# Graph attention on one core: drains moved ahead of a mask, one store of x + h turned into a DRAM copy, the first loads and turned pairs reordered

### Which function is being tuned?

```python
h = maximum(layernorm(x), 0)               # x: 8192 x 256, f32
hw = h @ W                                 # W: 256 x 256
s1, s2 = hw @ a[:256, 0], hw @ a[256:, 0]
e = leaky_relu(s1[:, None] + s2[None, :], negative_slope=0.01)
e = where(adj > 0, e, -9e15)               # adj: 8192 x 8192, int32
out = x + hw + softmax(e, axis=1) @ h
```

### What was edited?

In the blocks, `take_out` of the block before stands ahead of the mask of step 3, not behind it, and the denominators are made at step 7. In the setup, x + hW is stored once, into the output; the copy in the DRAM tensor is made by eight transfers from DRAM to DRAM of 1 MB each during the first block. The loads of `a` and W come right behind the first group of x, in this order, and the other groups are asked for once the first has landed. ScalarE copies the first turned pairs ahead of the second square root and of the first high part, and TensorE turns the first pair without a wait for the extended W. The scratch of the products with `a` moves to another buffer.

```diff
--- before.py
+++ after.py
@@ -105,7 +105,9 @@
         drained = acc[:, :, :].rearrange("p t f -> p (t f)").rearrange("p (c f) -> p c f", f=FQ)
         fold = tmp[:, :, :].rearrange("p s t -> p (s t)")
         ring_f = ring[:, :, :].bitcast(F32)
-        xh_dram = nc.dram_tensor("x_plus_hw", [N, F], F32, kind="Internal").ap().rearrange("(t p) f -> p t f", p=P)
+        xh_kept_dram = nc.dram_tensor("x_plus_hw", [N, F], F32, kind="Internal").ap()
+        xh_dram = xh_kept_dram.rearrange("(t p) f -> p t f", p=P)
+        xh_from, xh_to = (v.rearrange("(b p t) f -> b p (t f)", b=NB, p=P) for v in (out, xh_kept_dram))
 
         W0, S0 = NACC, NACC + IH
         sum_psum = psum[:, S0:S0 + IH, :].rearrange("p s i -> p (s i)")
@@ -117,7 +119,7 @@
         last_node_t = [early_p_lo[:, LS - 1, 0:2 * F], early_p_lo[:, LS - 1, 2 * F:4 * F]]
         last_s = psum[:, 0, 2 * P:2 * P + 2 * G].rearrange("p (k o) -> p k o", o=2)
         a_row = r_buf[:, 1, 0:2 * F].rearrange("p (s f) -> p s f", s=2)
-        products = r_buf[:, 0, :].rearrange("p (n f) -> p n f", f=F)
+        products = early_p_lo[:, 0, :].rearrange("p (n f) -> p n f", f=F)
         r_turned = r_buf[0:T, 1, 0:P]
         r_cols = tmp[:, 1, :]
         mean_diff, squares, square_diff = (nrm[:, n, :] for n in range(3))
@@ -139,6 +141,7 @@
 
         x_loaded = [sem(f"x_loaded{s}") for s in range(XS)]
         xh_stored = [sem(f"xh_stored{s}") for s in range(XS)]
+        xh_kept = sem("xh_kept")
         weights_loaded = sem("weights_loaded")
         ident_ready = sem("ident_ready")
         ones_ready = sem("ones_ready")
@@ -246,11 +249,12 @@
                 sp.dma_start(x_sb[:, bass.ts(g, G), :], x_t[:, bass.ts(g, G), :]).then_inc(x_loaded[s], 16)
 
             load_x(0, 0)
+            sp.dma_start(a_row, a.rearrange("(s n) o -> (s n o)", s=2).partition_broadcast(P)
+                         .rearrange("p (s n) -> p s n", s=2)).then_inc(weights_loaded, 16)
             for q in range(NQ):
                 sp.dma_start(wx[q * SQ:(q + 1) * SQ, :, 0:F], w.rearrange("(q k b) n -> q b k n", k=KF, b=SQ)[q])\
                     .then_inc(weights_loaded, 16)
-            sp.dma_start(a_row, a.rearrange("(s n) o -> (s n o)", s=2).partition_broadcast(P)
-                         .rearrange("p (s n) -> p s n", s=2)).then_inc(weights_loaded, 16)
+            sp.wait_ge(x_loaded[0], 16)
             for s in range(1, XS):
                 load_x(s, s)
             with sp.Fori(1, NI) as i:
@@ -269,7 +273,6 @@
 
                 sp.wait_ge(h_used, 2 + (g + 1) * PG)
                 sp.dma_start(out_t[:, bass.ts(g, G), :], xh[s]).then_inc(xh_stored[s], 16)
-                sp.dma_start(xh_dram[:, bass.ts(g, G), :], xh[s]).then_inc(xh_stored[s], 16)
 
             with sp.Fori(0, NI - 1) as i:
                 for s in range(XS):
@@ -284,12 +287,18 @@
                 if u == U // 2 - 1:
                     store_xh(NG - 1, XS - 1)
                 for s in (2 * u - (U - XS), 2 * u + 1 - (U - XS)):
-                    sp.wait_ge(xh_stored[s], 32 * NI)
+                    sp.wait_ge(xh_stored[s], 16 * NI)
                 load_adj(u, u)
 
             def load_row(b, slot):
                 row = r_dram.rearrange("t p -> (t p)")[bass.ts(b, IB)]
                 sp.dma_start(r_buf[:, slot, :], row.partition_broadcast(P)).then_inc(row_loaded[slot], 16)
+
+            def keep_xh(n):
+
+                for s in range(XS):
+                    sp.wait_ge(xh_stored[s], 16 * NI)
+                sp.dma_start(xh_to[bass.ds(n, 1), :, :], xh_from[bass.ds(n, 1), :, :]).then_inc(xh_kept, 16)
 
             def block_of_rows(b, slot, first=False, last=False):
                 if not first:
@@ -306,6 +315,10 @@
                 with sp.Fori(1, Q) as q:
                     for u in range(U // 2):
                         refill_at(b, q, u)
+                        if first and u == 1:
+                            keep_xh(q)
+                if first:
+                    keep_xh(0)
 
             def refill_at(b, q, u):
                 n = b * T + q * U + 2 * u
@@ -321,6 +334,7 @@
 
             sp.wait_ge(p_lo_ready, NB * T + 2 - U)
             sp.wait_ge(sum_done, NB * T + 2 - U)
+            sp.wait_ge(xh_kept, 16 * NB)
             sp.dma_start(out_tail, xh_dram[:, bass.ts(NB - 1, TB), :]).then_inc(tail_loaded, 16)
 
             for half in range(2):
@@ -401,6 +415,7 @@
 
             def add_out(b, q):
 
+                pool.wait_ge(xh_kept, 16 * NB)
                 pool.wait_ge(scaled, (b + 1) * NC)
                 pool.dma_start(out_squares[q][:, bass.ts(b, NC), :], drained[q * SQ:(q + 1) * SQ, :, :],
                                accum_op=ALU.add).then_inc(acc_stored, 16)
@@ -428,7 +443,7 @@
             block_of_rows(0, first=True)
 
             for s in range(XS):
-                pool.wait_ge(xh_stored[s], 32 * NI)
+                pool.wait_ge(xh_stored[s], 16 * NI)
             with pool.Fori(1, NB) as b:
                 block_of_rows(b)
 
@@ -475,14 +490,12 @@
                 to = last_node_t if last else node_t
                 nc.scalar.activation(to[pair], psum[:, pair, :], ACT.Copy).then_inc(node_t_ready, 1)
 
-            def group(g, s, ahead=3, free=True, first=False):
+            def group(g, s, ahead=3, free=True):
 
                 copy_turned(g, 0, ahead == 0)
                 if ahead >= 1:
                     nodes(g + 1, (s + 1) % XS, free)
                 copy_turned(g, 1, ahead == 0)
-                if first:
-                    root(2, 2)
                 if ahead >= 3:
                     root(g + 3, s + 3)
                 if ahead >= 1:
@@ -490,12 +503,16 @@
 
             root(0, 0)
             nodes(0, 0, False)
+            copy_turned(0, 0)
             root(1, 1)
+            copy_turned(0, 1)
+            nodes(1, 1, False)
             high_node(0, 0)
-
-            act.wait_ge(wx_ready, KF * 2)
-            for s in range(XS):
-                group(s, s, free=(s + 1 >= XS), first=(s == 0))
+            root(2, 2)
+            root(3, 3)
+            high_node(1, 1)
+            for s in range(1, XS):
+                group(s, s, free=(s + 1 >= XS))
             with act.Fori(1, NI - 1) as i:
                 for s in range(XS):
                     group(i * XS + s, s)
@@ -720,7 +737,7 @@
             def take_last_h(pair):
 
                 if pair == 0:
-                    dve.wait_ge(xh_stored[XS - 1], 32 * (NI - 1))
+                    dve.wait_ge(xh_stored[XS - 1], 16 * (NI - 1))
                 dve.wait_ge(last_h_ready, pair + 1)
                 nc.vector.tensor_tensor(xh[XS - 1][:, PG * pair:PG * (pair + 1), :],
                                         psum[:, 2 + pair, :].rearrange("p (k f) -> p k f", f=F),
@@ -731,9 +748,9 @@
                 group(s, s, loaded=32)
             with dve.Fori(1, NI - 1) as i:
                 for s in range(XS):
-                    group(i * XS + s, s, 32 * i, 16 * (i + 2))
+                    group(i * XS + s, s, 16 * i, 16 * (i + 2))
             for s in range(XS - 1):
-                group((NI - 1) * XS + s, s, 32 * (NI - 1), ahead=XS - 1 - s)
+                group((NI - 1) * XS + s, s, 16 * (NI - 1), ahead=XS - 1 - s)
             dve.wait_ge(last_s_ready, 1)
             nc.vector.tensor_copy(s_cols[:, T - G:T, :], last_s).then_inc(s_ready, 1)
             dve.wait_ge(s_ready, (NG - 1) * PG + 1)
@@ -831,7 +848,6 @@
                     nc.vector.transpose(turned_squares(bank), psum[:, bank, :]).then_inc(acc_free, 1)
                     if bank == 1:
                         take_sums(b)
-                denominators(b)
 
             def last_denominators(b, bank):
 
@@ -849,12 +865,12 @@
             def block_of_rows(b, first):
                 for k in range(U):
                     n = b * T + k
+                    if k == 3 and not first:
+                        take_out(b - 1)
                     if first and k == 0:
                         first_masked()
                     else:
                         masked(n, k, k, 16 * (b * Q + 1))
-                    if k == 3 and not first:
-                        take_out(b - 1)
                     if k > 0:
                         if k == 1:
                             start_sum(b, 0)
@@ -865,6 +881,8 @@
                         turn_sums(b - 1)
                     if k == 1 and not first:
                         partial_sums(b - 1)
+                    if k == U - 1 and not first:
+                        denominators(b - 1)
                     if first and k >= U - NQ:
                         q = k - (U - NQ)
                         dve.wait_ge(ident_ready, 2)
@@ -992,7 +1010,6 @@
         @block.tensor
         def _(pe):
             pe.wait_ge(ident_ready, 2)
-            pe.wait_ge(wx_ready, KF * 2)
 
             def turn_pair(g, s, pair):
 
@@ -1014,6 +1031,7 @@
                 last.then_inc(h_ready, 1)
 
             turn_pair(0, 0, 0)
+            pe.wait_ge(wx_ready, KF * 2)
```

### What did one profiled run look like?

The page is one execution under the profiler, slowest core; times in us unless marked ns, Lnnn a source line. Parts: engine busy times, 40 slices in busy tenths (PEclk is TensorE's granted clock), DMA queues, the critical chain, the costliest instruction groups (busy, mean ns, idle before and its releaser), DMA issues.

```text
span 1504.7 us, 25716 instructions
## 1 busy us (share of the span) xinstructions
PE 1478.6 (98%) x6603; PEld 1222.8 (81%) x6603; DVE 1406.8 (93%) x1950; ACT 1373.3 (91%) x1899; POOL 1308.7 (87%) x568
## 2 busy tenths in 40 slices
PE   6999999999999999999999999999999999999998
PEld 5878888888888888888888888888888888888886
DVE  7879999999999999999999999999999999999996
ACT  7989988899889998899989998899998999899984
POOL 2569988889989899898998899898998989988995
PEclk9999999999999999999999999999999999999999
DMA  9885655555855577555765568555675557655682
GB/s 325 278 292 198 214 191 191 200 196 198 218 188 202 191 205 210 205 198 191 200 208 196 195 199 219 187 203 191 201 211 207 195 195 200 210 178 195 200 218 85
DMA packets 127741, 307.83 MB, mean 205 GB/s; under 512 B 34240, under 2 KB 61120, under 8 KB 127696
## 3 DMA queue, kind: packets, MB, share of 16 engines
q1 hardware_dynamic: 98544, 299.91, 57.9%
q0 software_dynamic: 29152, 7.37, 5.8%
HBM read 282.07 MB, written 25.20 MB: 204 GB/s over the span
## 4 chain that ended last, share of the span: by engine, by line
PE 88%; DVE 4%; issue 3%; DMA 2%; ACT 2%; SPq 0%; DVEq 0%; POOL 0%; ACTq 0%
PE psum L1084 28%; PE psum L1078 28%; PE psum L1080 28%; PE psum L1012 2%; DVE ring L780 2%; DMA x_sb<-x 1%; ACT psum L517 1%; DVE psum L797 1%; DMA x_plus_hw<-ring 1%; PE psum L1002 1%; ACT p_hi L539 0%; DVE acc L831 0%; PE psum L1116 0%; PE psum L1033 0%; DVE ring L902 0%
## 5 line engine op out<-in xcount | busy, mean ns | idle before, releaser
L399 POOL TENSOR_TENSOR p_lo<-ring,p_hi 128x1024 fp32r<-128x1024 f32 x512 | 1246.5, 2486 | 130.8 <-ACT p_hi L539 124.0
L1078 PE MATMUL psum<-p_hi,node_hi 128*128 128x512 f32 x2048 | 797.9, 390 | 0.4 <-ACT p_hi L539 0.4
L1080 PE MATMUL psum<-p_hi,node_lo 128*128 128x512 f32 x2048 | 796.8, 389 | 0.0
L780 DVE SCALAR_TENSOR_TENSOR ring<-psum,f,ring 128x512 f32<-128x512 f32 x1022 | 719.2, 745 | 62.7 <-ACT psum L517 56.9
L517 ACT ACTIVATE psum<-r_buf,neg_f,f 128x512 f32<-128x512 f32 x1022 | 753.4, 767 | 20.1 <-DVE ring L780 19.1
L797 DVE TENSOR_TENSOR psum<-psum,ring 128x1024 f32<-128x1024 f32 x504 | 615.7, 1222 | 0.1
L539 ACT ACTIVATE p_hi<-ring 128x1024 fp32r<-128x1024 f32 x511 | 541.3, 1059 | 77.3 <-PE psum L1084 68.9
L1084 PE MATMUL psum<-p_lo,node_hi 128*128 128x512 f32 x2048 | 551.6, 389 | 1.6 <-POOL p_lo L399 1.6
L1084 PEld LDWEIGHTS psum<-p_lo,node_hi 128*128 128x128 f32 x2048 | 384.3, 188 | 82.2 <-POOL p_lo L399 2.4
L1078 PEld LDWEIGHTS psum<-p_hi,node_hi 128*128 128x128 f32 x2048 | 384.4, 188 | 81.6 <-ACT p_hi L539 0.9
L1080 PEld LDWEIGHTS psum<-p_hi,node_lo 128*128 128x128 f32 x2048 | 384.5, 188 | 79.2
(11 more groups left out here) (93 smaller groups left out, 204.5 us busy)
## 6 DMA issues: line engine op xcount, KB each, us to landing
ring<-adj_t SPq DMA_DIRECT2D x256, 1024.0 KB, 4.7
out<-ring SPq DMA_DIRECT2D x18, 512.0 KB, 3.1
x_sb<-x SPq DMA_DIRECT2D x16, 512.0 KB, 5.7
x_plus_hw<-ring SPq DMA_DIRECT2D x16, 512.0 KB, 4.3
out<-acc POOLq DMA_DIRECT2D x28, 256.0 KB, 4.5
r_buf<-r_rows SPq DMA_DIRECT2D x7, 512.0 KB, 5.4
ring<-x_plus_hw SPq DMA_DIRECT2D x1, 1024.0 KB, 5.5
wx<-w SPq DMA_DIRECT2D x4, 64.0 KB, 2.8
```

Source lines behind the costliest of these rows:

```text
L399: nc.gpsimd.tensor_tensor(p_lo[:, k % LS, :], ring_f[:, k, :], p_hi[:, k % HS, :].bitcast(F32), ALU.subtract).then_inc(p_lo_ready, 1)
L780: nc.vector.scalar_tensor_tensor(out=ring_f[:, k, columns], in0=psum[:, W0 + half, :], scalar=f1[:, bass.ts(jt, 1)], in1=ring[:, k, column ...
L1078: nc.tensor.matmul(psum[:, bank, :], node_hi[:, jt, features(bank)], p_hi[:, jt % HS, columns(bank)], start=(jt == 0), stop=False)
L1080: nc.tensor.matmul(psum[:, bank, :], node_lo[:, jt, features(bank)], p_hi[:, jt % HS, columns(bank)], start=False, stop=False)
```

### How fast was the old version?

| what | value |
|---|---|
| median of 3 runs | 1507.44 us (1507.05 to 1507.96) |
| profiled execution, its span | 1506.46 us, 1504.7 us |
| TensorE (PE) busy | 1478.6 us, 98% |
| VectorE (DVE) busy | 1406.8 us, 93% |
| ScalarE (ACT) busy | 1373.3 us, 91% |
| GpSimd (POOL) busy | 1308.7 us, 87% |
| TensorE's share of the chain that ended last | 88% |
| DMA busy share in the blocks (500 to 1400 us) | 0.63 |
| DMA busy share in the setup (10 to 40 us) | 1.07 to 1.10 |
| adjacency load, 1 MB, issue to landing | 4.7 us |

### What happened to the run time?

Faster: a run takes 0.61% less time than it did.

The kernel with the change took 1498.04 us (median; 1497.83 to 1499.0), the kernel before 1507.47 us beside it: 9.4 us less, a ratio of 0.9939 with a 95% interval of 0.9923 to 0.9954, which is 6.9 to 11.6 us.

The account below looks back on a forecast made before the run. The prediction took TensorE to bound the kernel nearly everywhere, busy 1478.6 of 1504.7 us. Its terms: 1507.4 - 6.0 (block ends) - 0.7 (start) = 1500.7 us, range 1498.5 to 1503.7.

Parts of the forecast that it names:

- The mechanism: At block ends, drains moved ahead of the 1.40 us mask free the first bank before TensorE's small product needs it.
- The step on what would be left of each gap: At seven block ends, gaps of about 1.05 us each would shrink to about 0.2 us: -6.0 us.
- The late mask: In the blocks, the delayed mask has three steps (8 us) of lead against some 3 us delay: costs nothing.
- The step that the saved stores were off the path: In the setup, saving stores of x + h would gain nothing; TensorE was taken as full until the blocks.
- The step on the order of the start: At the setup's start, first products near 11 us, fourth square root unchanged, next products 0.7 us sooner: -0.7 us.
- The copies from DRAM to DRAM: In the first block, 1 MB about every 22 us meets DMA engines busy 0.6 of the time: 0 us.
- The way that would have made the kernel slower: Eight copies queued with adjacency loads each starve VectorE about 1.5 us: 1512 us; chance of slower by over 0.2% 0.04.
- the two wrong terms: The block-end gain of 6.0 us, keeping 0.2 us of each gap, and the zero for saved setup stores.

### Why the prediction missed its range by half a microsecond, and what the runs showed

**The main cause: VectorE's drains stood behind a mask, and that held TensorE up by 1.06 us at each of seven block ends.** With the drains and the denominators moved, and nothing else, the kernel took 1499.61 us against 1507.78 us before, 8.2 us less, with an interval of 5.6 to 10.7 us. The distance between two block ends fell from 175.42 to 174.35 us, 7.5 us over seven. The mechanism was forecast rightly: in the kernel before, the mask of 1.40 us started at 265.84 us and the drain could only follow it at 267.15 us, while TensorE was ready for the bank at about 267.0 us. That the whole chain counts, and not the first drain, was shown by draining only the first bank ahead: 1506.54 us against 1507.52 us for the kernel before, measured beside it, and a distance of 175.37 us. There the small product started at once, and the next block's first product waited instead, until VectorE, now behind the mask and the second drain, had copied the sums.

One statement of the Trainium skill bears on this. "PSUM — Partial Sum Buffer", section "PSUM bank collisions raise a hardware error", says that two engines must not access the same bank in the same partitions at once and that the hardware does not stall them. By that, the program's own semaphore has to hold TensorE back, and a wait can only be made to end sooner. The trace of the kernel before fits this: two drains ran from 267.15 us for 1.30 us together, and TensorE started its small product in the first bank at 268.00 us, when the first of them was over and the second, of another bank, still ran. What happens without the wait was not tried.

**The step on what would be left of each gap was wrong in size.** The prediction took about 1.05 us for a gap, which the traces confirm, and then kept 0.2 us of it, since the four drains of 0.7 us run close behind TensorE's banks: 6.0 us in place of 7.5. The traces after show no wait for a drain at all. The first drain started at 265.14 us, 0.9 us ahead of the third bank's last product at 266.02 us, and the copy of the sums began at 266.59 us, still before TensorE had begun its last product in the fourth bank at 266.94 us. That the drains run close behind TensorE was right, but TensorE does not need a bank again at once. The first two drains took 1.35 us together, so the first ended at about 265.8 us, and the small product started in that bank at 266.25 us; to the other banks TensorE comes back only in the next block. The copy ended at 266.78 us and that block's first product started at 267.17 us; the last drain ended at 268.09 us and the fourth bank was needed at 268.56 us. At each of these places some 0.4 us were to spare, so nothing of the gap was left. This term was worth 1.5 us.

**The late mask cost nothing, as forecast.** The mask of step 3 came at 268.01 us, behind the drains, and TensorE never waited for its result. 0.6 us more of VectorE's work ahead of it, the denominators, changed nothing either: 1499.23 us.

**The step that the saved stores were off the path was wrong.** The prediction put them at nothing and took TensorE to be full from 20 us until the blocks begin. TensorE was busy 9.97 of 10 us between 30 and 40 us, but the trace of the kernel before already had two gaps around that, of 0.29 us before 22.27 us and of 0.43 us before 40.40 us, and in front of the second a wait of VectorE for a store. VectorE may not write x + h into a slot until the stores from it have landed. With two stores for each group, VectorE waited for one once in each of five traces, for 1.3, 1.3, 1.6, 1.8 and 2.4 us; in the kernel before the products behind it started 0.6 us late, at 40.40 us. With one store VectorE waited 0.8 us once or not at all. The stores also landed sooner: from 10 to 40 us they took 8.0 to 8.9 us in the five traces (medians), and 6.6 to 7.3 us in the three with one store. The products that follow the last pair began at 81.94, 81.97, 82.11, 82.31 and 83.00 us in those five traces, 82.27 us in the mean, and at 81.12, 81.28 and 81.44 us in three with one store, 81.28 us in the mean: 1.0 us. With the single store and its copies alone the kernel took 1506.55 us against 1507.52 us, 1.0 us less. Its interval for the ratio, 0.9983 to 1.0002, would allow no change; what speaks for the store is the traces.

**The step on the order of the start had its sign and its first part right, and its end wrong.** The prediction said that the first products would start near 11 us, that the fourth square root would stay at 17.48 us, and that the products of the next group would come 0.7 us sooner and stay ahead. They started at 10.86 us; the root came at 17.49 us; the next products came at 19.18 us, 0.46 us sooner. But the second pair of that group waited 0.65 us for VectorE's x + h and started at 22.28 us, against 22.27 us before. VectorE's order had not changed, and it set the pace there. With the order of the start alone the kernel took 1507.37 us against 1507.78 us, within its interval (0.9988 to 1.0007), and the products after the last pair began at 81.97 us against 81.94 us. In that run's trace the pair did start sooner, at 21.80 us, and the longer wait for a store, 1.8 in place of 1.3 us, took it back. So most of the 0.66 us by which the setup ended sooner came from the store; beside a single store the order may keep 0.2 to 0.3 us (81.12 and 81.28 us with it, 81.44 us without it), which is no more than two traces of one program may differ by.

**The copies from DRAM to DRAM cost nothing that shows.** Between 110 and 265 us of the first block, with seven of them issued, the transfers of the main queue took 70.0% of the DMA engines' time against 58.2% before. The adjacency loads landed in 4.8 us against 4.7 (medians), and VectorE waited for none of them. The way that would have made the kernel slower, in which each copy starves VectorE, did not occur.

**The sum.** 7.5 us from the block ends and 1.0 us from the store make 8.5 us; the medians say 9.4, the profiled executions 8.35 (1506.46 against 1498.11). The interval of 6.9 to 11.6 us holds all three, so the difference need not have a cause of its own. The two halves measured apart, 8.2 us for the block ends and 1.8 us for the setup, add up to 10.0 us. The profiled execution of the kernel before was 1.0 us faster than its median, and its setup ended first among the five traces with two stores, 0.3 us ahead of their mean. That it was a lucky execution may explain a part of the last microsecond; this is argued and not shown, and the rest stays open. The result missed the range by less than two executions of one kernel differ (the highest of the four, 1499.0 us, lay inside it); the two wrong terms, 1.5 and 1.0 us, are what the traces show.

### What carries over to other kernels?

When a faster engine waits at a stage's end for another to empty its buffers, look at what that other engine does just before: work that has steps of lead to spare can stand behind work that has none. Follow the whole chain back to the first product of the next stage, since moving one link only moves the wait. A group of stores counts as off the path only if nobody reuses the slot that they read from; a wait that appears once in a trace can be longer in the next execution.

### What did the runs show of the hardware?

In the run with the block ends alone, TensorE's granted clock fell just after the first products of the adjacency. The columns are busy us with the count in brackets for PE, PEld, DVE, ACT and POOL, then the granted clock, DMA share and GB/s:

```profile
95.00:97.00 2.00, 1.56 (x6) 1.14 (x6) 2.00 (x3) 2.00 (x4) 1.39 (x1) 0.80 0.55 187
97.00:99.00 2.00, 2.00 (x6) 1.63 (x5) 2.00 (x4) 2.00 (x3) 1.96 (x2) 0.50 0.49 78
99.00:101.00 2.00, 2.00 (x9) 1.55 (x9) 2.00 (x4) 2.00 (x3) 1.88 (x2) 0.85 0.94 389
101.00:103.00 2.00, 2.00 (x10) 1.66 (x9) 2.00 (x4) 1.88 (x3) 2.00 (x2) 1.00 0.90 332
```

A clock of 0.50 is the lower of the two levels, 1.2 GHz. TensorE had been busy 1.05 of 2 us from 93 us on, waiting for GpSimd's low part, and 1.56 of the next 2. The kernel before had 1.19 and 1.58 of 2 us in the same stretches, and its clock stayed at 1.00. The dip cost about 0.9 us: the small product came at 268.03 us, though the setup had ended only 0.17 us later than before and the gap of 1.07 us was gone. The Trainium skill, "TensorE: Matmul & The Clock Gate", section "Part 1: The HAM clock gate (the "warmup" mystery)", says that a gate on the array's clock halves it according to how busy the array has been; the trace agrees in the level, 0.50, and in the place, right behind waits. It does not show that the busy time decides it: with only the first bank drained ahead, TensorE was busy less from 93 us on, 0.85 and then 1.56 of 2 us, and with the denominators left inside the drains 0.81 and 1.56, and both times the clock stayed at 1.00. The dip hides most of what the drains gave at the first block end, 0.9 of 1.07 us, and lengthens the whole profiled execution by as much, which is why its span, 1498.2 us, is a poorer measure than the distance between block ends.

Such dips may be a part of the scatter between executions. Of the 38 executions of the kernel before that were measured beside the experiments, the ten whose mean granted clock was 0.998, as in the profiled execution with the dip, took 1508.4 us in the mean, and the other 28, at 0.999 or 1.000, took 1507.5 us. Where in those executions the clock fell was not recorded.
